# A fused attention and mixture-of-experts kernel on eight cores: earlier filling products, last maxima copied into rows, no bias product, other orders of work

## The diff under test

- The filling products at the start read a tile `heat` that VectorE clears first, in place of an identity that GpSimd makes. There are 22 of them in place of 9, and five more stand between the product that centres the tokens and the router product.
- The gate weights of experts 0 and 1 come by a transfer each, and those of experts 2 and 3 ahead of the second part of x.
- The last group's turned maxima are copied into `rows`, half by ScalarE and half by VectorE, and the `adder` product is gone. For that, pairs 6 and 7 are spread to partitions 16 to 63 and 80 to 127, with two transfers per pair.
- The product of the output projection with the value bias is gone, and the value bias is added where the turned context is copied.
- The raw copies ("W") are VectorE's.
- The turns "C", "M0" and "M1" are 128 columns wide, over cleared columns.
- All four orders are changed.

```diff
-WARMING = 9
+WARMING = 22
...
 PE_ORDER = """
-    N0 L G0 G1 T0 G2 Q G3 G5 T1 G6 K0 C T2 G4 S0 S1 K1 V1 G7 V0 U2 A0.0 A0.1 S2 U0 U1 A0.2 A0.3 S3 D2 U4 A0.4
-    A0.5 U3 U7 A1.0 A1.1 U5 U6 A1.2 A1.3 M0 D0 D4 A1.4 A1.5 D5 D3 A2.0 A2.1 B0.0 D7 O A2.2 A2.3 M1 D1 D6 A2.4
-    A2.5 B0.1 B0.2 A3.0 B0.3 P0.0 B0.4 A3.1 B1.0 M2 P0.1 P0.2 A3.2 B1.1 B1.2 P0.3 P0.4 A3.3 B1.3 B1.4 P1.0 P1.1
-    A3.4 B2.0 B2.1 P1.2 A3.5 P1.3 B2.2 B2.3 P1.4 P2.0 P2.1 P2.2 M3 R1 B2.4 B3.0 P2.3 P2.4 B3.1 B3.2 P3.0 P3.1
-    B3.3 B3.4 R2 R3.0 P3.2 P3.3 P3.4 X0 R3.1 J0 X1 J1""".split()
+    N0 f5 L G0 G1 T0 G3 Q G2 G5 G4 T1 G6 K0 C T2 G7 S1 S0 K1 V1 V0 U0 U1 U2 A0.0 A0.1 S2 S3 U3 A0.2 A0.3 D0 A0.4 U7
+    A0.5 A1.0 U6 D3 A1.1 A1.2 M0 U5 U4 A1.3 A1.4 D2 A1.5 D7 A2.0 A2.1 D4 D5 A2.2 A2.3 M1 D1 D6 A2.4 A2.5 B0.0
+    B0.1 A3.0 B0.2 P0.0 A3.1 B0.3 B0.4 P0.1 P0.2 M2 A3.2 B1.0 B1.1 P0.3 P0.4 A3.3 B1.2 P1.0 B1.3 A3.4 B1.4 P1.1
+    A3.5 B2.0 B2.1 P1.2 P1.3 P1.4 B2.2 B2.3 M3 R1 B2.4 P2.0 P2.1 P2.2 B3.0 B3.1 P2.3 P2.4 P3.0 B3.2 B3.3 P3.1 R2
+    R3.0 B3.4 P3.2 P3.3 P3.4 X0 R3.1 J0 X1 J1""".split()
 DVE_ORDER = """
-    clear stat0 step step step fine0 step step norm0 step step stat1 step stat2 fine1 step norm1 fine2 step step
-    step step restq step step rest0 lowq low0 rest1 low1 A0.0 A0.1 A0.2 A0.3 A0.4 A0.5 A1.0 m0 A1.1 A1.2 A1.3
-    A1.4 A1.5 m1 A2.0 A2.1 o A2.2 A2.3 A2.4 A2.5 z1 A3.0 m2 A3.1 A3.2 A3.3 A3.4 A3.5 m3 z2 R1 z3 R2 R3.0 Y0 R3.1
-    Y1 J0 J1""".split()
+    clear stat0 fine0 step step norm0 step step step step step step step stat1 stat2 fine1 step norm1 fine2 step
+    step step step step restq rest0 lowq low0 rest1 low1 A0.0 A0.1 A0.2 A0.3 A0.4 A0.5 A1.0 m0 A1.1 A1.2 A1.3
+    A1.4 A1.5 m1 A2.0 A2.1 A2.2 A2.3 A2.4 A2.5 A3.0 m2 z1 A3.1 A3.2 A3.3 A3.4 A3.5 m3 W1 c3 R1 z2 W2 z3 W3.0
+    R3.0 R2 W3.1 Y0 R3.1 Y1 J0 J1""".split()
 ACT_ORDER = """
-    N root0 G0 own G1 root1 e G2 root2 highq G3 G5 t0 norm G6 high0 C t1 midq mid0 G4 S1 high1 V1 S0 mid1 V0 G7
-    U2 S2 U0 U1 S3 U4 U3 U5 U7 M0 U6 B0.0 M1 Z B0.1 B0.2 B0.3 B0.4 M2 B1.0 B1.1 B1.2 B1.3 B1.4 B2.0 B2.1 B2.2 W1
-    B2.3 M3 B2.4 B3.0 W2 B3.1 B3.2 W3.0 B3.3 B3.4 W3.1""".split()
+    N root0 G0 G1 own e G3 highq root1 G2 root2 G5 G4 t0 norm G6 C t1 high0 S0 midq S1 mid0 G7 high1 V1 U0 mid1
+    V0 U1 U2 S3 S2 U3 U7 U6 M0 U5 U4 M1 Z B0.0 B0.1 B0.2 B0.3 B0.4 M2 B1.0 B1.1 B1.2 B1.3 B1.4 B2.0 B2.1 B2.2 M3
+    B2.3 B2.4 B3.0 B3.1 B3.2 B3.3 B3.4""".split()
 POOL_ORDER = """
-    hq dq h0 d0 S1 h1 S0 H2 d1 S2 H0 S3 H4 H1 H5 H7 H3 H6""".split()
+    hq h0 S0 d0 dq S1 h1 H0 d1 H1 S3 H3 H2 S2 H6 H7 H5 H4""".split()
...
+        m_wide = sb("m_wide", [P, 2, P])
+        m_words = m_wide[:, :, 0:8 * (1 + MP)].rearrange("p g (r s b) -> p g r s b", r=2, b=4)
         m_last = sb("m_last", [P, 4, 2, 64])
         m_turned = sb("m_turned", [2 * (1 + MP) * 4, 2, P], BF16)
-        m_added = sb("m_added", [P, 2, TOK], BF16)
-        adder = sb("adder", [P, P], BF16)
...
+        def last_maxima(r):
+            return rows[64 * r:64 * r + FIRST, LAST_PAIRS, 0:TOK].rearrange("q h (b v) -> q h b v", b=4)
+
+        def turned_maxima(r):
+            return ps[64 * r:64 * r + FIRST, BANKS["M3"][0], 0:TOK].bitcast(BF16)\
+                .rearrange("q (b h v) -> q h b v", b=4, h=2)
...
+            def spread_apart(pair, done):
+                first = 64 * (pair % 2) + pair // 2
+                for r in range(2):
+                    sp.dma_start(rows[64 * r + FIRST:64 * (r + 1), pair, :], terms[first + 32 * r:first + 32 * r + 29:4, :, :])\
+                      .then_inc(done, 16)
...
-            two(w_gate, gates_loaded, w_g, 0)
+            sp.dma_start(w_g[:, 0:1, :], w_gate[0, :, 0:1, :]).then_inc(gates_loaded[0], 16)
+            sp.dma_start(w_g[:, 1:2, :], w_gate[0, :, 1:2, :]).then_inc(gates_loaded[1], 16)
             sp.dma_start(keys_sb[:, :], keys_in).then_inc(keys_loaded, 16)
+            gates(1)
             sp.dma_start(x_sb[:, PARTS[1], :], x_rest_in[0]).then_inc(x_loaded[1], 16)
-            two(w_gate, gates_loaded, w_g, 1)
             sp.dma_start(x_sb[:, PARTS[2], :], x_rest_in[1]).then_inc(x_loaded[2], 16)
-            two(w_gate, gates_loaded, w_g, 2)
+            gates(2)
             sp.dma_start(values_sb[:, :], values_in).then_inc(values_loaded, 16)
-            two(w_gate, gates_loaded, w_g, 3)
-            for i in range(4):
-                two(w_up, ups_loaded, w_u, i)
+            gates(3)
+            ups(0)
+            ups(1)
+            ups(2)
+            ups(3)
...
-                        nc.scalar.activation(m_added[:, :, :].rearrange("r h (b v) -> r h b v", b=4),
-                                             ps[:, BANKS[what][0], 0:TOK].bitcast(BF16)
-                                             .rearrange("r (b h v) -> r h b v", b=4, h=2), ACT.Copy)\
-                          .then_inc(small_copied, 1)
+                        nc.scalar.activation(last_maxima(0), turned_maxima(0), ACT.Copy).then_inc(maxima_copied, 1)
...
+            nc.vector.memset(heat[:, :], 0.0).then_inc(heat_ready, 1)
...
+                elif what == "c3":
+                    dve.wait_ge(turned, count(PE_ORDER, "CM", "M3"))
+                    nc.vector.tensor_copy(last_maxima(1), turned_maxima(1)).then_inc(maxima_copied, 1)
...
-                    dve.wait_ge(bias_ready, 1)
-                    nc.vector.scalar_tensor_tensor(out=x_bg[:, :], in0=g_sb[:, :], scalar=bias[:, 0:1], in1=x_own,
+                    dve.wait_ge(end_loaded, 16)
+                    nc.vector.scalar_tensor_tensor(out=x_bg[:, :], in0=g_sb[:, :], scalar=b_o, in1=x_own,
...
+                elif kind == "W":
+                    g, tiles = part_of(what)
+                    last_unit = FIRST_DONE if what == "W3.0" else NB - 1
+                    dve.wait_ge(pv_done, count(PE_ORDER, "P", f"P{g}.{last_unit}"))
+                    if g == 1:
+                        nc.vector.tensor_copy(raw[:, 0:2, :].rearrange("p g t -> p (g t)"), ps[:, 3, :])\
+                          .then_inc(raw_copied, 1)
+                    else:
+                        at = slice(tiles[0] * P, (tiles[-1] + 1) * P)
+                        bank = 3 if what == "W3.0" else 2
+                        nc.vector.tensor_copy(raw[:, g, at], ps[:, bank, at]).then_inc(raw_copied, 1)
                 elif kind == "R":
...
-                    nc.vector.tensor_copy(context_t[:, t * P:(t + 1) * P], ps[:, BANKS[f"X{t}"][0], 0:P])\
+                    dve.wait_ge(end_loaded, 16)
+                    nc.vector.tensor_scalar(context_t[:, t * P:(t + 1) * P], ps[:, BANKS[f"X{t}"][0], 0:P], b_v, None, ALU.add)\
...
-                    nc.tensor.matmul(ps[:, 3, 0:P], ident_h[:, :], ident_h[:, :], start=True, stop=True)
+                    nc.tensor.matmul(ps[:, 3, 0:P], heat[:, :], heat[:, :], start=True, stop=True)
...
-            pe.wait_ge(ident_ready, 1)
+            pe.wait_ge(heat_ready, 1)
...
-                elif kind == "O":
-
-                    free(what)
-                    pe.wait_ge(end_loaded, 16)
-                    nc.tensor.matmul(ps[:, bank, 0:1], w_o, b_v, start=True, stop=True).then_inc(bias_done, 1)
...
-                        last = nc.tensor.transpose(ps[0:32, bank, 0:64].bitcast(BF16),
-                                                   high_half(m_words[:, g % 2, :, :, :]
-                                                             .rearrange("p r s b -> p (r s b)")), ident_h[:, :])
+                        cols = P if g < 2 else 32
+                        last = nc.tensor.transpose(ps[0:cols, bank, 0:64].bitcast(BF16),
+                                                   high_half(m_wide[:, g % 2, 0:cols]), ident_h[:, :])
...
-                    if g == LAST:
-                        start = 0
-                        for n, piece in enumerate(pieces):
-                            for r in range(2):
-                                side = slice(64 * r, 64 * (r + 1))
-                                both = ps[:, bank + r, 0:2 * each].rearrange("p (h w) -> p h w", h=2)
-                                last = nc.tensor.matmul(both[:, :, start:start + width(piece)], adder[side, :],
-                                                        m_added[side, :, slice(*span(piece))], start=False,
-                                                        stop=(not hidden_at and n == len(pieces) - 1))
-                            start += width(piece)
+                    for h in range(2):
+                        for r in range(2):
+                            side = slice(*(LAST_ROWS if g == LAST else B_ROWS)[r])
+                            start = h * each
+                            for n, piece in enumerate(pieces):
+                                kb = piece[0]
+                                last = nc.tensor.matmul(ps[:, bank + r, start:start + width(piece)],
+                                                        rows[side, 2 * g + h, TOK + kb * P:TOK + (kb + 1) * P],
```

(105 more changed lines are left out.)

1 line of the change is left out of this document (removed).

## The computation

```python
xn = _layernorm(x)
# attention: the mask hides every key j > i
qkv = xn @ in_proj_w.T + in_proj_b
scores = einsum('bqhd,bkhd->bhqk', q, k) * d ** -0.5
scores = where(j > i, -inf, scores)
ctx = einsum('bhqk,bkhd->bqhd', softmax(scores), v)
s = ctx @ out_proj_w.T + out_proj_b
# experts
probs = softmax(xn @ Wr); k_vals, k_ids = top_k(probs, 2)
k_w = k_vals / sum(k_vals); combine = scatter of k_w at k_ids
for each expert e:
    acc += combine[:, e] * ((relu(xn @ Wg[e]) * (xn @ Wu[e])) @ Wd[e])
return x + s * silu(acc)
```

## The kernel as it stood

| quantity | value |
|---|---|
| time, median of three runs | 74.03 us |
| profiled execution, its own time | 74.59 us |
| its span on the slowest core | 72.4 us |
| TensorE (PE) busy | 63.7 us, 88% |
| VectorE (DVE) busy | 47.4 us, 65% |
| ScalarE (ACT) busy | 41.4 us, 57% |
| GpSimd (POOL) busy | 27.4 us, 38% |
| share of the chain that ended last: TensorE, DMA, ScalarE, VectorE | 69%, 9%, 6%, 4% |
| ScalarE busy, 46 to 62 us | 14.3 of 16 us |
| VectorE busy, 46 to 62 us | 12.0 of 16 us |

### Its profile

One profiled execution on the slowest core, in us unless ns is written; L12 is line 12 of the kernel. 1 busy time (PEld: TensorE's weight loads), 2 busy tenths in 40 slices (PEclk: granted clock), 3 DMA queues, 4 the chain that ended last, 5 costly groups with the idle time before them and its releaser, 6 DMA issues.

```text
span 72.4 us, 2153 instructions; the slowest of 8 cores (70.2 to 72.4 us)
## 1 busy us (share of the span) xinstructions
PE 63.7 (88%) x858; PEld 44.3 (61%) x858; DVE 47.4 (65%) x141; ACT 41.4 (57%) x74; POOL 27.4 (38%) x39
## 2 busy tenths in 40 slices
PE   0669999999999999989999989798999999989520
PEld 0429778875797756746667646454754768777210
DVE  4843996960843859939879968977774898003370
ACT  5112318899999663315203521699798898987100
POOL 5999912200679699981995300000000000000000
PEclk9999999999999999999999999999999999999995
DMA  0779999950013006999740000000000000000001
GB/s 4 153 217 172 294 262 353 298 222 0 0 42 121 9 5 181 254 174 302 197 148 7 0 0 1 3 9 0 2 11 0 0 9 0 9 0 9 0 16 56
DMA packets 4045, 6.40 MB, mean 88 GB/s; under 512 B 644, under 2 KB 2180, under 8 KB 4036
## 3 DMA queue, kind: packets, MB, share of 16 engines
q1 hardware_dynamic: 3892, 6.21, 31.2%
q10 hardware_dynamic: 144, 0.07, 0.3%
HBM read 4.15 MB, written 0.13 MB: 59 GB/s over the span
## 4 chain that ended last, share of the span: by engine, by line
PE 69%; DMA 9%; ACT 6%; DVE 4%; issue 3%; SPq 2%; POOL 2%; DVEq 0%; ACTq 0%
PE ps L967 16%; PE ps L1100 11%; PE ps L998 9%; PE ps L1055 7%; PE ps L1017 6%; DMA rows<-terms 5%; DMA turned_sb<-turned_in 4%; ACT probs L602 3%; PE ps L942 2%; SPq L392 2%; DVE mx L804 2%; PE ps L933 2%; PE ps L1113 2%; PE ps L924 2%; PE ps L914 2%
## 5 line engine op out<-in xcount | busy, mean ns | idle before, releaser
L800 DVE TENSOR_REDUCE mx<-ps 128x2 f32<-128x1024 f32 (+1 forms) x18 | 18.1, 1043 | 4.4 <-PE ps L1025 2.7
L602 ACT ACTIVATE probs<-ps 128x896 f32<-128x896 f32 (+2 forms) x20 | 17.8, 936 | 4.1 <-PE ps L1080 3.9
L486 POOL TENSOR_TENSOR gate<-gate,up_sb 128x256 f32<-128x256 f32 x16 | 11.1, 723 | 3.1 <-ACT up_sb L557 3.1
L967 PE MATMUL ps<-centred,w_g 128*128 128x256 f32 x32 | 10.7, 479 | 0.0
L1100 PE MATMUL ps<-probs,v_all 128*9 128x128 f32 (+7 forms) x288 | 10.0, 273 | 0.2 <-ACT probs L602 0.2
L557 ACT ACTIVATE up_sb<-ps 128x512 f32<-128x512 f32 x8 | 4.7, 597 | 8.2 <-PE ps L967 5.2
L1017 PE MATMUL ps<-rows 64*64 64x512 bf16 (+2 forms) x96 | 8.1, 357 | 0.8 <-DVE bias L827 0.3
L804 DVE TENSOR_REDUCE mx<-ps 128x1 f32<-128x512 f32 (+1 forms) x12 | 6.7, 598 | 3.1 <-PE ps L1025 1.9
L998 PE MATMUL ps<-gate,w_d 128*128 128x256 f32 x32 | 8.1, 392 | 0.0
L967 PEld LDWEIGHTS ps<-centred,w_g 128*128 128x128 f32 x32 | 7.4, 245 | 1.1
L967 PE MATMUL ps<-weighed,w_u 128*128 128x256 f32 x32 | 7.9, 386 | 0.0
(11 more groups left out here) (126 smaller groups left out, 86.9 us busy)
## 6 DMA issues: line engine op xcount, KB each, us to landing
rows<-terms SPq DMA_DIRECT2D x6, 240.0 KB, 6.4
w_g<-w_gate SPq DMA_DIRECT2D x4, 256.0 KB, 5.8
w_u<-w_up SPq DMA_DIRECT2D x4, 256.0 KB, 7.8
w_d<-w_down SPq DMA_DIRECT2D x2, 512.0 KB, 7.8
x_sb<-x_rest_in SPq DMA_DIRECT2D x2, 192.0 KB, 5.5
rows<-terms SPq DMA_DIRECT2D x2, 144.0 KB, 2.4
rows<-terms SPq DMA_DIRECT2D x2, 96.0 KB, 2.1
rows<-m_turned SPq DMA_DIRECT2D x12, 1.5 KB
```

The costliest lines, as they stand in the source:

```text
L486: nc.gpsimd.tensor_tensor(hid[:, e, half], gate[:, e, half], up_sb[:, (n - 1) % 3, half], ALU.mult)\
L602: nc.scalar.activation(probs[:, n % PROBS, :, 0:cols], ps[:, bank:bank + 2, 0:cols], ACT.Exp, scale=SCALE).then_inc(exp_done, 1)
L800: nc.vector.tensor_reduce(mx[:, g % 2, :, pb, piece], ps[:, bank:bank + 2, 0:keys], X, ALU.max)\
L967: last = nc.tensor.matmul(ps[:, bank, c * TOK:(c + 1) * TOK], weights[:, e, c * P:(c + 1) * P], moving, start=True, stop=True)
```

## Timing with the edit

Faster: a run takes 1.4% less time than it did.

| | before | after |
|---|---|---|
| executions compared | 73.84 to 74.09 us | 72.76 and 73.00 us |
| ratio after to before | 1 | 0.986, 95% interval 0.981 to 0.991 |
| profiled execution, its own time | 74.59 us | 72.76 us |
| span on the slowest core | 72.4 us | 70.7 us |
| TensorE busy | 63.7 us, 88% | 64.3 us, 91% |

The change makes the kernel faster by 1.4%, about 1.0 us, where 2.8 us were forecast. The profiled execution before, with 74.59 us, was 0.6 us above the median, so the spans of 72.4 and 70.7 us overstate the gain.

A forecast was written before the change was run, and what follows sets the result against it. The prediction took TensorE, busy 88% of the span, to bound the kernel. Its terms summed as 74.03 - 1.6 - 0.4 - 0.9 = 71.1, given as 71.2 us, 8 in 10 between 69.7 and 72.8.

The forecast's parts named there:

- the bias product: Output projection: the value-bias product with its round trip held TensorE from 41.73 to 42.17 us; removing it saves 0.4 us.
- the last group's adding products: Last group: six adding products cost 0.23 us on TensorE; all 24 go, saving 0.9 us on the path.
- the removed products: Bias product and last group's adding products: 1.3 us removed, which later maxima and last rows could outweigh.
- I keep 1.6 us: Start: TensorE's fast rate comes some microseconds earlier; 2.7 us at most, of which 1.6 us reaches the end.
- the new orders: Engine orders: they bring gates and relus forward, given as support for keeping 1.6 us, with no cost in the sum.
- worth nothing either way within 0.2 us: Late stretch: raw copies leave ScalarE, 90% busy, for VectorE with 4 us free; no effect beyond 0.2 us.
- the wider turns, put at nothing: Turns widened over cleared columns: wider turns and clears were forecast to change nothing.

## Review

### Why the prediction had the direction and missed the size

The forecast took 1.6 us off for an earlier fast rate of TensorE, 0.4 for the bias product and 0.9 for the last group's adding products, 2.9 us together (given as 71.2 us, 2.8 less than before), and nothing for the raw copies. The kernel gained 1.0 us. Below, "the fill" is the earlier and longer filling products, and "second turn" the moment when TensorE turns the second part of x.

**The direction was right, and so, roughly, were the sizes of the removed products by themselves.** Putting 24 products of zeros back where the last group's adding products stood cost 0.73 us (forecast 0.9). Dropping the bias product shortened its own stretch by 0.56 us (forecast 0.4), measured with the orders of before.

**The main cause of the measured 1.0 us is the fill, and the fill alone.** The kernel before with nothing but the earlier and longer filling products takes 72.91 to 73.03 us, ratio 0.988, against 0.986 for the whole change. The changed kernel without the fill has the ratio 1.019. Everything else together adds nothing on top of the fill. The direction of the whole therefore hangs on the fill alone, and not on the removed products.

**First wrong step: "I keep 1.6 us" for the early fast rate.** It brought about 0.9 in the kernel before. I read one core and took its rate as that of the chip. Each core's rate doubles at a moment of its own, and the slowest core is the time. With TensorE filled without a gap from 1.00 us, three of eight cores had the fast rate for their first eight gate products (1.99 us), and five still took 3.6 to 3.8 us, and rose only at about 9.4 to 10.3 us. Over the six profiled executions of kernels with this fill it was 24 of 48 cores, at least two late ones in each, the latest near 10.9 us. So the gain at the end is not the move from 12 to 5 us but from the latest core before (near 12.6 us) to the latest core after (near 10.3 us), with second turns at 14.46 us before and 13.21 us with the fill alone. The Trainium skill, TensorE: Matmul & The Clock Gate, section "What's actually happening", says of the activity window behind this that "it doesn't reset when your kernel starts", so the moment depends on where in it the first product falls; by that rule, the trace agrees that the moment differs from core to core. For the size of it the page gives ±500 ns, and the measurement decides: the five late cores lie about 0.9 us apart, but the three early ones rose some 4 us ahead of them. That five cores stay slow for more than 8 us of unbroken products isn't explained by a run here. And on cores with the early rise, TensorE with the fill alone waited up to 0.97 us for VectorE's normalised tokens and up to 0.94 us for the first gate weights, so that part of the rate was lost too.

**Second wrong step: adding the terms as if the new orders were free.** I took the removed products (1.3 us) off the sum and gave the orders nothing on the other side. The account of the whole change, against the kernel with the fill alone, from the slowest core of each for the second turn and from core 1 for the rest:

| what | us |
|---|---|
| second turn on the slowest core, 13.21 to 14.40 | +1.2 |
| of that, one more expert's gate products ahead of it | 0.86 |
| from there to the end, 55.5 to 54.3 | -1.2 |
| that gate gone from behind the second turn | -0.86 |
| adding products | -0.75 |
| bias product on the chain (0.13) and the wait behind it (0.32) | -0.45 |
| fewer waits in the tail and ahead of the last maxima | -0.4 |
| TensorE waits around the first scores, before 0, after 0.56 and 0.11 | +0.7 |
| TensorE busy longer for the same products | +0.55 |

The gate is no gain, only a move. The other 0.3 us of the first row are not taken apart. The 0.7 us come since the first scores start 10.0 us after the second turn and not 8.8: ScalarE copies two spread gate weights ahead of the middle cut of the keys, and two up products stand ahead of the scores. Undoing that place did not bring it back: with the copies behind the cut again, the first scores came 0.6 us sooner, but TensorE then stood 1.5 us ahead of them, 1.1 of it for the tokens of an up product, and the kernel took 74.7 us. The 0.55 us are not taken apart in full. One part can be read off the chain: between scores a lone expert product of four records costs 1.06 us and a pair 1.92, so each lone one costs 0.1 us more, and the new order has more of them. The Trainium skill, TensorEngine Tiling (Array Packing), section "Key Properties", says that a change of the tiling mode drains the engine; the scores use 64-row tiles and the expert products the full array, and the 0.2 us that such a stretch takes over the 0.86 us of four products agrees, though no run isolates it.

**Third wrong step: the raw copies "worth nothing either way within 0.2 us".** Back on ScalarE within the new orders they cost 1.9 us in the tail (13.62 us in place of 11.73), since each stands behind an exponential of about 1 us while TensorE waits to turn that context. The busy shares didn't show it; the place in the order did. With the orders of before the kernel with the fill kept its copies on ScalarE and took 72.9 us, as the whole change does, so I read the move as no gain of its own but a condition of the new order. The move alone, on the kernel before, was not run.

**What stays open.** The three parts of the fill (earlier start, more products, five in the wait) were not separated, and neither the other order of the gate weights' transfers nor the wider turns, put at nothing, were run alone. Whether the orders of before, with the banks kept apart and VectorE's copies placed well, would turn the 1.3 us into time was not tried. All parts of the change under the orders of before took 72.54 to 72.98 us, with 1.04 us lost to a turn that had slipped onto a PSUM bank still being read. Nor is it known why the first transfers that spread the terms into `rows` landed in 3.1 us, not 2.4, when the fill was taken out of the changed kernel. For that reason too, the fill is worth more there than in the kernel before: ratio 1.019 without it and 0.986 with it.

### What to carry to other kernels

Read every core, not one: where something differs from core to core, the gain is the difference of the slowest core before and the slowest after. Measure a change of many parts by its parts, each alone and each taken out, since a sum of removed work need not reach the end: here 1.3 us of removed products left no gain beyond the fill's clear of noise, under either set of orders. An order that moves work from behind a mark to ahead of it gains nothing by that. When a product is taken out, look at what it numbered: buffers or banks given by turns shift for all that follows.

### What the runs showed of the hardware that was not expected

- TensorE can stay at the lower of its two rates for over 8 us of unbroken products. It ran from 1.00 us without a gap on five cores of the changed kernel, and eight float32 gate products begun at 6.24 us took 3.61 us, against 1.99 us on another core; the granted clock of these stretches reads 1.00 in both.
- The first two transfers of 144 KB that spread terms into `rows` landed in 2.4 us in the kernel before and in all six with the new fill, and in 3.1 us in the one with the new orders and the old fill, on every core alike as far as the first scores show (10.7 to 11.2 us after the second turn, against 10.0).
